# Unread TensorE products in layer 0's prologue, and layer 1's norm on centred rows from TensorE

## What was changed

In layer 0's prologue eight unread products are put on TensorE between its steps, four more ahead of the loop's first use of `chl` and four ahead of the next step. GpSimd builds `middle`, the identity minus 1/64 inside each 64 by 64 block. In front of layer 1, TensorE adds the old centred rows (`ident` times `hx`) and `res` times `middle` in PSUM, which gives the new centred rows; a class `RowNorm` squares and scales these from PSUM. The plain turned `res` goes to other banks, and its addition to `x` is moved between steps of the norm. The second half of the squares of the head weights and the copy of all of them come after that, followed by six unread products instead of five; two large unread products and three small ones in layer 1 are taken out. `twin` is now in the order of the parts, and the copies to `xt` reorder its columns.

```diff
+    centred, raw = ([bank[:, c][:, 0:2 * P] for c in halves] for bank in (ps_b, ps_d))
+    rows_before = hx[:].rearrange("p (q k) f -> p k q f", q=2)
...
+        nc.gpsimd.memset(middle[:], 0.0).then_inc(S["middle"], 1)
+        pool.wait_ge(S["middle"], 1)
+        for rows in rows_of:
+            nc.gpsimd.memset(middle[rows, rows], -1.0 / F).then_inc(S["middle"], 1)
+        pool.wait_ge(S["middle"], 3)
+        nc.gpsimd.tensor_tensor(middle[:], middle[:], ident[:], ALU.add).then_inc(S["middle"], 1)
...
         after("he_done")
         nc.tensor.matmul(u_ps, fcw[0:F], he[:], start=True, stop=True).then_inc(S["ut"], 1)
+        after("tanh_b", 2)
+        keep_busy(ps_c[:, 0:P], 1)
         after("ut_out")
         after("agg2", 4)
         after("spread", 3)
         nc.tensor.matmul(se_ps, av_rep[:], u_t[:], start=True, stop=True).then_inc(S["se"], 1)
+        keep_busy(ps_c[:, 0:P], 2)
         turn_rows(2, untied(0))
         turn_rows(3, ("lc", 1))
+        keep_busy(ps_c[:, 0:P], 2)
         turn_rows(4, untied(1))
+        keep_busy(ps_c[:, 0:P], 2)
         after("blo", 2)
         after("selectors", 2)
         after(*untied(2))
         b_in(0)
         turn_rows(5, ("tanh_b", 2))
         after(*untied(3))
+        keep_busy(ps_d[:, 0:P], 1)
         after("c_n")
...
             if s == LAG:
+                after(*untied(6))
+                keep_busy(ps_c[:, 0:P], 4)
                 after("chi", 2)
+            if s == LAG + 1:
+                after("zc_done", LAG + 1)
+                keep_busy(ps_b[:, 0:P], 4)
             if LAG <= s < PAIRS + LAG:
...
-        weights.square(pe, ps_c[:, halves[1]], other_t, range(HEADS // 2, HEADS))
+        for part in range(2):
+            nc.tensor.matmul(centred[part], ident[:], rows_before[:, 2 * part:2 * part + 2], start=True, stop=False)
+        after("middle", 4)
         for part in range(2):
             after("res", part + 1)
-            for k in (2 * part, 2 * part + 1):
-                last = nc.tensor.transpose(ps_b[:, part * HALF + (k % 2) * P:part * HALF + (k % 2 + 1) * P],
-                                           res[:, k * P:(k + 1) * P], ident[:])
+            tiles = [res[:, k * P:(k + 1) * P] for k in (2 * part, 2 * part + 1)]
+            for k, tile in enumerate(tiles):
+                last = nc.tensor.matmul(centred[part][:, k * P:(k + 1) * P], tile, middle[:], start=False,
+                                        stop=(k == 1))
+            last.then_inc(S["centred"], 1)
+            for k, tile in enumerate(tiles):
+                last = nc.tensor.transpose(raw[part][:, k * P:(k + 1) * P], tile, ident[:])
             last.then_inc(S["res_t"], 1)
-        keep_busy(ps_d[:, 0:P], 5)
+        weights.square(pe, ps_c[:, halves[1]], other_t, range(HEADS // 2, HEADS))
+        keep_busy(ps_c[:, 0:P], 6)
...
             tt(res[:, c], res[:, c], base[:, c], ALU.add).then_inc(S["res"], 1)
-        for part in range(2):
-            after("res_t", part + 1)
-            tiles = x[:].rearrange("p (q k) f -> p k q f", q=2)[:, 2 * part:2 * part + 2]
-            tt(tiles, tiles, ps_b[:, part * HALF:part * HALF + 2 * P].rearrange("p (k q f) -> p k q f", k=2, f=F),
-               ALU.add).then_inc(S["added"], 1)
...
-        weights.copy_squared(act, ps_c[:, halves[1]])
         fn(norm.early[:], eps[:], ACT.Sqrt)
...
-    norm = LayerNorm(nc, ctx, "layer1", cat[0][:].rearrange("p (k f) -> p k f", f=F), eps)
+    centred, raw, ps_g = carried
+    norm = RowNorm(nc, ctx, "layer1", cat[0], eps, centred, done["centred"])
...
-            pe.wait_ge(weights.g_ready, 1)
-            for q in range(2):
-                nc.tensor.matmul(banks[q], ident[:], ww[:, 0:4, :].rearrange("p h d -> p (h d)"), start=True, stop=True)
             def keep_busy(times):
                 for _ in range(times):
                     nc.tensor.matmul(at.ps_turn[0][:, 0:P], ident[:], ident[:], start=True, stop=True)
 
-            pe.wait_ge(norm.squared, 2)
-            keep_busy(3)
-            pe.wait_ge(norm.rooted, len(norm.parts) if norm.first else 1)
+            pe.wait_ge(norm.rooted, 1)
             keep_busy(2)
-            for q in range(2):
-                pe.wait_ge(norm.normed, q + 1)
-                for m in range(TPH * q, TPH * (q + 1)):
-                    last = nc.tensor.transpose(at.ps_score[0][:, m * P:(m + 1) * P],
-                                               twin[:, m].rearrange("p c f -> p (c f)"), ident[:])
+            for part in range(2):
+                pe.wait_ge(norm.normed, part + 1)
+                for n in range(TPH):
+                    last = nc.tensor.transpose(ps_rows[part][:, n * P:(n + 1) * P],
+                                               twin[:, TPH * part + n].rearrange("p c f -> p (c f)"), ident[:])
                 last.then_inc(xt_turned, 1)
             keep_busy(3)
+            pe.wait_ge(weights.g_ready, 1)
+            pe.wait_ge(added, 2)
             pe.wait_ge(xt_ready, 2)
             project(0, banks)
...
-            dve.wait_ge(done["added"], 2)
-            norm.on_vector(dve, x, hx, twin)
+            rows = x[:].rearrange("p (q k) f -> p k q f", q=2)
+
+            def add_rows(part):
+                dve.wait_ge(done["res_t"], part + 1)
+                tiles = rows[:, 2 * part:2 * part + 2]
+                nc.vector.tensor_tensor(tiles, tiles, raw[part].rearrange("p (k q f) -> p k q f", k=2, f=F), ALU.add)\
+                    .then_inc(added, 1)
+
+            add_rows(0)
+            for part in range(2):
+                norm.vary(dve, part)
+            add_rows(1)
+            norm.scale(dve, twin)
...
-            nc.vector.tensor_copy(xt[:, halves[1]], at.ps_score[0][:, halves[1]]).then_inc(xt_ready, 1)
+            nc.vector.tensor_copy(columns(1), ps_rows[1].rearrange("p (k q n) -> p q k n", k=2, q=2)).then_inc(xt_ready, 1)
...
-            norm.on_scalar(act, hx)
+            norm.on_scalar(act)
+            weights.copy_squared(act, ps_g)
...
-            copy(xt[:, halves[0]], at.ps_score[0][:, halves[0]]).then_inc(xt_ready, 1)
+            copy(columns(0), ps_rows[0].rearrange("p (k q n) -> p q k n", k=2, q=2)).then_inc(xt_ready, 1)
...
+class RowNorm:
+
+
+    def __init__(self, nc, ctx, name, squares, eps, rows, centred):
+        self.nc, self.squares, self.eps, self.centred = nc, squares, eps, centred
+        self.rows = rows
+        sb = lambda n: ctx.enter_context(nc.sbuf_tensor(f"{name}_ln_{n}", [P, NT], F32))
+        self.var, self.root, self.rstd = (sb(n) for n in ("var", "root", "rstd"))
+        sem = lambda n: nc.alloc_semaphore(f"{name}_ln_{n}")
+        self.squared, self.varied, self.rooted, self.inverted, self.normed = (
+            sem(n) for n in ("squared", "varied", "rooted", "inverted", "normed"))
+        self.four = [slice(TPH * part, TPH * (part + 1)) for part in range(2)]
+
+    def on_scalar(self, act):
+        for part, rows in enumerate(self.rows):
+            act.wait_ge(self.centred, part + 1)
+            self.nc.scalar.activation(self.squares[:, part * 2 * P:(part + 1) * 2 * P], rows, ACT.Square,
+                                      scale=F ** -0.5).then_inc(self.squared, 1)
+        act.wait_ge(self.varied, 2)
+        self.nc.scalar.activation(self.root[:], self.var[:], ACT.Sqrt, bias=self.eps[:, 0:1]).then_inc(self.rooted, 1)
+
+    def vary(self, dve, part):
+        dve.wait_ge(self.squared, part + 1)
+        self.nc.vector.tensor_reduce(self.var[:, self.four[part]],
+                                     self.squares[:, part * 2 * P:(part + 1) * 2 * P].rearrange("p (t f) -> p t f", f=F),
+                                     AX.X, ALU.add).then_inc(self.varied, 1)
+
+    def scale(self, dve, doubled):
+        vector = self.nc.vector
+        dve.wait_ge(self.rooted, 1)
+        vector.reciprocal(self.rstd[:], self.root[:]).then_inc(self.inverted, 1)
+        dve.wait_ge(self.inverted, 1)
+        for part, rows in enumerate(self.rows):
+            factor = self.rstd[:, self.four[part]].unsqueeze(2).broadcast_to([P, TPH, F])
+            for c in range(2):
+                last = vector.scalar_tensor_tensor(out=doubled[:, self.four[part], c, :],
+                                                   in0=rows.rearrange("p (t f) -> p t f", f=F), scalar=0.0,
+                                                   in1=factor, op0=ALU.max, op1=ALU.mult)
+            last.then_inc(self.normed, 1)
```

More of the change, by code:

```diff
@@ L52, in layer0 @@
     av_rep, av_neg = sb("av_rep", [P, P]), sb("av_neg", [P, P])
+    middle = sb("middle", [P, P])
     ones, sel = sb("ones", [P, P]), sb("sel", [P, PAIRS, 2, F], F32R)
@@ L92, in layer0 @@
              "b_in zc_done r_done ex_done t_done c_in u_done folded "
-             "si si_out g d sg sg_out diff wt base dw res res_t added")
+             "si si_out g d sg sg_out diff wt base dw res res_t middle centred")
     S = {n: nc.alloc_semaphore(f"l0_{n}") for n in names.split()}
@@ L627, in layer0 @@
```

(23 more changed lines are left out.)

## The program it belongs to

```python
h = jnp.maximum(_layernorm(x, axis=-1), 0.0)
x = x + _L0_gnn_ref(h, ...)        # hypergraph layer, 1024 nodes, 64 hyperedges
h = jnp.maximum(_layernorm(x, axis=-1), 0.0)
x = x + _L1_gnn_ref(h, adj, ...)   # 8 heads of attention and an output layer
...
# the core of layer 0
    beta = jax.nn.sigmoid((h @ a_gn)[:, None, :] + (agg @ a_ge)[:, :, None])
    all_he = beta[..., None] * h[:, None, :, :] + (1.0 - beta[..., None]) * agg[:, :, None, :]
    all_he = jax.nn.elu(all_he)
    coefs1 = jax.nn.softmax(logits2, axis=-1)
    g = jnp.einsum('bne,benf->bnf', coefs1, all_he)
    pair = jnp.stack([industry, g], axis=2)
    coefs2 = jax.nn.softmax(attn_scores(pair), axis=-1)
    out = jnp.einsum('bnk,bnkf->bnf', coefs2, pair)
```

## The kernel as it stood

| what | value |
|---|---|
| time, median of 3 | 410.95 us (410.93 to 412.33) |
| time of the profiled execution | 410.97 us |
| span of its slowest core | 409.2 us |
| busy in the span: PE, DVE, ACT, POOL | 93%, 76%, 74%, 40% |
| mean granted clock, cores 0 and 1; cores 2 to 7 | 0.984, 0.985; 0.986 to 0.990 |
| core 1, 26 to 28 and 28 to 30 us: granted clock | 0.50, 0.50 |
| core 1, 36 to 38 us: PE busy, granted clock | 0.48 us, 1.00 |
| core 1, ACT idle before the `adj_t` copy at 28.31 us | 0.63 us |
| core 1, second half of the squares of the head weights, at 122.60 us | PE, 8 instructions in 1.10 us |
| core 1, layer 1's norm on DVE from 125.29 us | totals 0.74, centring 0.75, variance 0.76, scaling into `twin` 1.43 us |

### Profiler output for the unedited kernel

One profiled execution on the slowest core, in us unless ns is written; L12 is line 12 of the kernel. 1 busy time (PEld: TensorE's weight loads), 2 busy tenths in 40 slices (PEclk: granted clock), 3 DMA queues, 4 the chain that ended last, 5 costly groups with the idle time before them and its releaser, 6 DMA issues.

```text
span 409.2 us, 8006 instructions; the slowest of 8 cores (407.1 to 409.2 us)
## 1 busy us (share of the span) xinstructions
PE 378.8 (93%) x3144; PEld 199.0 (49%) x3144; DVE 312.0 (76%) x572; ACT 303.9 (74%) x477; POOL 163.1 (40%) x140
## 2 busy tenths in 40 slices
PE   8877999999999889999999999999999899888884
PEld 7653333333446344544454444445443356756753
DVE  4699999999868896877778777878723957785883
ACT  5799799998836686777768677777744947976982
POOL 3205799999930654444334344444400001000003
PEclk9978999999999999999999999999999999999999
DMA  5790000000000000000000000000000000000001
GB/s 132 229 198 17 0 2 0 1 2 0 1 2 0 2 0 2 2 2 2 0 2 2 2 2 0 2 2 2 0 2 0 2 2 0 2 2 2 0 4 26
DMA packets 9493, 6.61 MB, mean 16 GB/s; under 512 B 7280, under 2 KB 8432, under 8 KB 9456
## 3 DMA queue, kind: packets, MB, share of 16 engines
q1 hardware_dynamic: 9456, 6.10, 6.2%
HBM read 5.84 MB, written 0.26 MB: 15 GB/s over the span
## 4 chain that ended last, share of the span: by engine, by line
PE 55%; DVE 19%; ACT 12%; issue 8%; POOL 5%; DVEq 0%; ACTq 0%; POOLq 0%
PE bank L720 12%; PE bank L882 11%; PE bank L693 8%; DVE l_prob L665 5%; POOL l_r L160 5%; DVE l_zc L371 4%; PE bank L732 4%; ACT l_prob L1766 3%; ACT l_ex L536 2%; PE bank L912 2%; PE bank L1586 2%; DVE l_pt L712 2%; ACT l_prob L1760 2%; PE l_ps_d L202 2%; PE l_ps_c L185 1%
## 5 line engine op out<-in xcount | busy, mean ns | idle before, releaser
L683 POOL TENSOR_SCALAR l_prob<-l_prob,l_rowinv 128x1024 f32<-128x1024 f32 x64 | 71.7, 1121 | 89.9 <-DVE l_rowinv L679 88.1
L672 ACT ACTIVATE l_prob<-l_prob,l_negmax 128x1024 f32<-128x1024 f32 x72 | 82.5, 1148 | 32.2 <-DVE l_negmax L665 32.1
L665 DVE CUSTOM_DVE_ANT_0 l_prob<-bank,mask 128x1024 f32<-128x1024 f32 x72 | 87.5, 1217 | 13.2 <-PE bank L882 12.0
L160 POOL TENSOR_TENSOR l_r<-l_r,l_ex 128x1024 f32<-128x1024 f32 x32 | 75.7, 2388 | 23.1 <-ACT l_ex L536 22.9
L693 PEld LDWEIGHTS bank<-ident,l_prob 64*128 64x128 f32 x1152 | 44.5, 138 | 53.1 <-issue 35.1
L712 DVE COPY l_pt<-bank 128x512 f32<-128x512 f32 x72 | 49.4, 687 | 26.0 <-PE bank L693 26.0
L882 PE MATMUL bank<-y,xt 64*128 64x512 f32 x256 | 63.3, 606 | 1.0 <-DVE l_negmax L665 0.6
L705 ACT ACTIVATE l_pt<-bank 128x512 f32<-128x512 f32 x72 | 42.5, 591 | 18.0 <-PE bank L693 17.2
L693 PE MATMUL bank<-ident,l_prob 64*128 64x64 f32 x1152 | 49.8, 225 | 3.9 <-DVE l_pt L712 3.5
L720 PE MATMUL bank<-l_pt,twin 128*64 128x512 f32 x224 | 52.6, 600 | 0.0
L530 ACT ACTIVATE l_r<-l_zc,l_nagg 128x1024 f32<-128x1024 f32 x32 | 36.7, 1147 | 7.0 <-DVE l_zc L371 6.8
(11 more groups left out here) (297 smaller groups left out, 554.3 us busy)
## 6 DMA issues: line engine op xcount, KB each, us to landing
pairs<-in_adj_dram SPq DMA_DIRECT2D x4, 1024.0 KB, 11.6
l_ww<-in_L_gnn_Wh_dram SPq DMA_DIRECT2D x2, 256.0 KB, 16.0
x<-in_x_dram SPq DMA_DIRECT2D x1, 256.0 KB, 3.1
l_r<-in_L_gnn_H_dram SPq DMA_DIRECT2D x1, 256.0 KB, 3.4
l_wo<-in_L_gnn_W_out_dram SPq DMA_DIRECT2D x1, 256.0 KB, 15.0
out_dram<-x SPq DMA_DIRECT2D x1, 192.0 KB, 2.4
l_w_in<-in_L_gnn_W_dram SPq DMA_DIRECT2D x2, 32.0 KB, 2.6
l_fcw<-in_L_gnn_fcW_dram SPq DMA_DIRECT2D x2, 32.0 KB, 7.9
```

The lines of the kernel that those rows point to most:

```text
L160: nc.gpsimd.tensor_tensor(r[s % 4][:], r[s % 4][:], ex[s % 2][:], ALU.add).then_inc(S["t_done"], 1)
L665: self.nc.vector.tensor_tensor_reduce(out=self.prob[i % 4][:], in0=score, in1=mask, scale=-1.0, scalar=3.0e38, op0=ALU.add, op1=ALU.min, a ...
L672: self.nc.scalar.activation(self.prob[i % 4][:], self.prob[i % 4][:], ACT.Exp, bias=self.negmax[:, c], scale=-1.0, accum_out=self.rowsum[: ...
L683: self.nc.gpsimd.tensor_scalar(self.prob[i % 4][:], self.prob[i % 4][:], self.rowinv[:, i % 4:i % 4 + 1], 1.0, ALU.mult, ALU.mult).then_in ...
```

## A guess before measuring

The prediction took the slowest core, core 1 at 409.2 us, to set the time of a chain through all four layers. Terms 1.1 + 0.3 + 1.0 = 2.4 us off 410.95 gave 408.6 us, range 407.2 to 410.2.

## Measured

Change in run time: -0.42%.

| | before | changed |
|---|---|---|
| median time, 22 executions each | 410.98 us | 409.67 us |
| lowest, highest | 410.61, 449.99 us | 407.85, 411.77 us |
| time, span of the slowest core in the profile | 410.97, 409.2 us | 411.77, 410.0 us |

The ratio to the kernel before is 0.9958, with a 95% interval of 0.9945 to 0.9972. The medians differ by 1.31 us, and a ratio of 0.9958 is 1.7 us: ten executions of the changed kernel took 407.85 to 409.10 us and twelve, in which some core was late, 409.42 to 411.77 us, so its median stands between two groups.

A forecast was written before the change was run, and what follows sets the result against it.

The forecast's parts named there:

- The likeliest case: Whole kernel: faster by over 0.5%, given chance 0.58, against 0.35 for within 0.5% and 0.07 for slower.
- the slowest core comes down to the next slowest: End of kernel: if the clock stays up, core 1 (409.2 us) comes down to core 6 (408.1 us), minus 1.1 us.
- the way to 413.1 us: Layer 0's loop: fillers run late at a lower clock, delay needed products, leave the drop; about 413.1 us; slower given 0.07.
- The clock in the loop: First loop steps, 38 to 42 us: unread products fill two idle stretches and hold TensorE's clock; minus 1.1 us.
- The clock in the prologue: Layer 0's prologue, 26 to 30 us: fillers lift the half clock; only 0.3 us, as ScalarE is nearly unbroken.
- The norm: Between the layers, on every core's path: transposes of normed rows near 128.2 instead of 129.03; about 1.0 us gained, not 2.
- PE in front of the norm: Ahead of the normed rows' transposes: PE's products, squares and unread products last until near 128.2; VectorE's chain is ready near 127.

## Looking back

### Why the time fell in the forecast range, and why the gain came out smaller than forecast

The forecast was 408.6 us, 2.4 us off 410.95. Measured were 409.67 us, 1.3 us off 410.98, a ratio of 0.9958 (0.9945 to 0.9972). The time lies in the range of 407.2 to 410.2 us. The likeliest case, faster by over 0.5%, did not come by the ratio. That the median fell into the range is in part luck: the gain on cores that nothing holds up was larger than forecast, late loads on single cores were not in the sum at all, and the two errors have opposite signs.

**Main cause of the outcome.** The unread products keep TensorE's clock up and the new norm is shorter, and with both, seven of eight cores of the changed kernel's profile end at 405.4 to 406.3 us. Before, two cores that lost the clock at 38 to 42 us ended at 409.1 and 409.2 us and the six others at 407.1 to 408.1 us. The slowest core that nothing holds up so comes down by 2.9 us. But the time is that of the slowest of all, and in 12 of 22 executions at least one core ended above 407.5 us (15 of 176 cores). In the one of these executions that was traced it is a core at 410.0 us, with PE idle for 3.90 us on the third of the four adjacency transfers. With only the unread products put into the kernel before, the traced slow core, at 411.4 us, had waited for the second and third of these transfers (1.03 and 0.69 us). That the other 14 late cores have the same cause is not shown: with the weights' loads held back until the adjacency has landed, the traced slow core, at 408.5 us, had waited for a small load and not for the adjacency. With this hold the changed kernel took 408.7 us, while the same hold left the kernel before where it was (0.9998).

**The step that was wrong: the slowest core comes down to the next slowest.** The forecast took the core at 409.2 us down to the 408.1 us of another core of the same profile, as what would be left once the clock stayed up. The spans are draws, and the change moves the other cores too. In 43 executions of the kernel before, 38 had a core between 408.8 and 409.6 us with a mean granted clock of 0.985 or less, and a core in this band was the slowest in 26. This hid late transfers on other cores: in the profile of before three cores waited 1.98 to 2.41 us for the third adjacency transfer and still ended at 407.7 and 407.8 us. The change takes that cover away.

**That a late core gains nothing.** The chance that the unread products run late at a lower clock was named in the forecast, but for the loop and for all cores, as the way to 413.1 us. It happens in the prologue, on late cores alone. With the third transfer made late on all cores, the kernel before took 415.24 us and the changed one 413.72 us, but the transfers landed at different times in the two. Counted from the turn of the third pair of adjacency tiles to the end, the eight cores took 382.4 us in the mean before and 382.2 us changed. On two cores that turned that pair at 29.04 and 29.10 us, with spans of 411.9 and 411.7 us, the unread products, at 1.2 GHz after a wait of about 5 us, pushed PE's next useful work back by 1.50 us, and the shorter norm paid for it.

**The clock in the loop: right in kind, more in size.** On the core at 409.2 us the granted clock between 38 and 42 us was 0.66 and 0.50, and on the same core of the changed kernel it is 1.00. ScalarE's wait for VectorE behind this stretch went from 2.59 to 1.22 us, 1.37 us where the forecast had 1.1 us. Four of the seven undisturbed cores lose the clock at 32 to 36 us now, and still end at 405.8 to 406.3 us.

**The clock in the prologue: too small.** The forecast had 0.3 us, because ScalarE had hardly a gap there. On the same core ScalarE's Relu ahead of that wait starts at 38.31 us instead of 39.55 us, 1.24 us sooner, though the third pair of adjacency tiles was turned at 24.64 us and at 24.57 us. On the six others that nothing held up it starts between 1.43 us sooner and 0.11 us later. The unread products alone took the executions without a late core to 409.13 to 410.22 us, where the kernel before had a median of 411.25 us, and all executions to a ratio of 0.9971, or 1.2 us.

**The norm: a little too small.** The forecast had 1.0 us. The traces show 1.43 us (12.21 to 10.78 us from the first `g` to the first projection), and the norm alone measured a ratio of 0.9973, 1.1 us.

**PE in front of the norm: right, a little too slow.** The forecast let PE and not VectorE bound the new norm. PE has no idle time there: it goes from the last product on `middle` at 121.78 us to the transposes of `twin` at 125.19 us, 3.41 us where 3.9 us were counted. Each group starts before the one ahead of it has ended: the centred products and transposes took 0.73 us and not 0.8, the squares 0.84 and not 1.0, the unread products 1.84 and not 2.1.

### What to carry to other kernels

When the time is the slowest of eight cores, read every core of several executions before a gain is summed up: a loss that some core nearly always has covers smaller random losses, and its removal uncovers them. Unread products that hold TensorE's clock are free only while their input gaps are really gaps. Put them where PE waits for other engines' work and not behind a wait for a transfer, since after a long wait they can run at half the clock in front of the useful product. With the third transfer made late in the changed kernel, six cores that had waited 3.23 to 5.77 us for it did the turn behind the wait at half the clock (1.11 or 1.12 us), two that had waited 1.52 and 2.48 us at the full one (0.72 and 0.71 us).

### What the runs showed of the hardware that was not expected

Equal idleness did not give equal clocks. Between 36 and 38 us of the kernel before, PE was busy for 0.48 us on core 1 and 0.47 us on core 4; core 1 then had 0.66 and 0.50, core 4 stayed at 1.00. The lines of core 4, with the stretch, its length, the busy us and instructions of PE, weight loads, VectorE, ScalarE and GpSimd, the granted clock, and the share and GB/s of DMA:

```profile
36.00:38.00 2.00, 0.47 (x2) 0.26 (x2) 2.00 (x3) 2.00 (x3) 2.00 (x1) 1.00 0.04 1
38.00:40.00 2.00, 2.00 (x14) 0.73 (x15) 2.00 (x3) 2.00 (x3) 0.44 (x2) 1.00 0.00 0
```

The Trainium skill, TensorE: Matmul & The Clock Gate, Part 1, says that the monitor's window runs free of the kernel, so that the number of slow matmuls differs from run to run. The spread of the low clock over different cores in different executions agrees with it: which cores end at 408.8 to 409.6 us changes from one execution to the next. What decides it on a single core no run here shows.

A single transfer can land about 2 us later on one of eight cores that run the same program than on any of the others. In the profile of the changed kernel the third adjacency transfer took 10.5 to 15.8 us from issue to landing on seven cores and 17.7 us on the eighth, and the third pair was turned at 23.32 to 25.53 us on seven and at 27.42 us on the eighth. Whether the traffic of one core or of all causes it is not settled. With the weights' loads held back 1 of 48 cores of the changed kernel ended above 407.5 us, against 15 of 176 without, but the third transfer still took 10.8 to 17.0 us there, and with the same hold in the kernel before weight loads of TensorE on one core still waited 2.19 us for it.
